# Writing out the eight groups of a layer on every engine in a local-attention pipeline

## The chip, the cores and the metric

The kernel runs on one core of a Trainium2 chip. The metric is the device time of one execution in microseconds (us). Five engines work side by side, each with an instruction stream of its own: TensorE (PE in the profile, its weight loads PEld), VectorE (DVE), ScalarE (ACT), GpSimd (POOL) and SyncE (SP), which here issues the DMAs. They wait for each other through semaphores alone.

## The reference

The reference runs four blocks over x of 4 batches, 1024 tokens, 128 channels, each followed by a layer norm. The change touches only the last block, a local stack of six layers:

```
for i in range(DEPTH):
    x = attn_layer(shift_tokens(x), Wqkv[i], q_scale[i], k_scale[i], Wo[i]) + x
    x = ffn_layer(shift_tokens(x), ln_g[i], ln_b[i], W1[i], b1[i], W2[i], b2[i]) + x
```

`attn_layer` makes queries, keys and values of 16 heads of 64, normalises and rotates queries and keys, and lets each window of 32 tokens attend to itself and to the window before. `ffn_layer` is a layer norm and a gated feed-forward.

## The kernel before

The kernel works through four stages, A to D, one after the other; `local_stack` (stage D) is the last block of the reference. It takes the tokens in tiles of 128. Four tiles make a group (`q` from 0 to 3 in the code), eight groups (`u`, `NCH` of them) a layer, six layers (`l`) the stack: 48 groups, 192 tiles. The order of the work is written by hand for each engine; what one engine does in one group is the body of a loop, and the engines run through 48 such bodies. Semaphore thresholds are computed with `count(kind, g, q, u)` from the group number `g = NCH * l + u`, which lies in a register as long as `l` or `u` is a loop variable.

On TensorE a tile is: two mask matmuls (`put_masks`, L1681), 64 small matmuls that weigh the values of the tile before (`weigh`, L1703), 64 small matmuls for the scores (`make_scores`, L1689), then by the table `ORDER` the values (L1649), queries and keys (L1656), transposes (L1660), and last the output projection `W` (`project`, L1676). The feed-forward of the group before is woven in: its centre and variance in `q = 1`, its up-projections in `q = 2` (L1724, L1726), its down-projection in `q = 3` (L1730). The masks wait for the banks that ScalarE's squares of the keys leave (`bank_free`); the weighing waits for the transposed probabilities that ScalarE copies out of PSUM (`D_probs_t`) and for the values that SP's DMAs put in place (`stage_values`).

VectorE scales what was weighed (`take_outs`, L1970), takes row maxima and sums (L1953 to L1964), rotates queries and keys (`rope`, L1927 to L1929), sums squares (L1934) and adds the results (`add_x`, L1976). ScalarE squares, exponentiates and copies. GpSimd makes the norms' reciprocal roots (`finish`, L1619 to L1625), SP moves windows between buffers.

The loops before are nested, over layers and over groups:

```
with pe.Fori(0, LAYERS) as l:
    with pe.Fori(0, NCH) as u:
        g = NCH * l + u
```

So it is on TensorE (L1767, L1768), ScalarE (L1889, L1890) and GpSimd (L1635, L1636). VectorE loops over seven groups and has the eighth written out (L2050, L2051); SP has the first and the eighth written out and loops over the six between (L1603, L1605).

Of the kernel before, what the change touches and what calls it, by code (L numbers as in the profile page):

```python
# [27 lines left out]
NCH = B * S // CH  # L28
# [1341 lines left out]
def local_stack(nc, x, w, consts):  # L1370
# [16 lines left out]
    with ExitStack() as ctx:  # L1387
# [97 lines left out]
        def in_batch(u):  # L1485

            return u % 2
# [13 lines left out]
        with nc.Block() as block:  # L1501
            @block.sync
            def _(sp):
                for tile, name in ((mask, "mask"), (ident16, "ident16")):
                    sp.dma_start(tile[:], w[name]).then_inc(loaded, 16)
                sp.wait_ge(loaded, 16 * LOADS)
# [17 lines left out]
        def _(sp):  # L1524
# [76 lines left out]
            sp.wait_ge(act_took, FIRST.index(V1) + 1)  # L1601
            stage_values(0)
            with sp.Fori(0, LAYERS) as l:  # L1603
                group(l, 0, first=True)
                with sp.Fori(1, NCH - 1) as u:  # L1605
                    group(l, u)
                group(l, NCH - 1, last=True)
            sp.wait_ge(dve_took, count("dve", "last", None, W))
            stage(x_chunk, xb, chunk_column(NCH - 1), CH, chunk_staged)

        @block.gpsimd
        def _(pool):
            def finish(m, roped_at, turned_at):

                for which in range(2):
                    pool.wait_ge(dve_took, roped_at[which])
                    if turned_at:
                        pool.wait_ge(unit, turned_at[which])
                    pool.tensor_tensor(roped[:, which, :], by_cos[:, which, :], by_sin[:, which, :], ALU.add).then_inc(cos_sin_added, 1)  # L1619
                    pool.wait_ge(clamped, 2 * m + which + 1)  # L1620
                    pool.tensor_tensor(rnorm[:, which, :], norm2_c[:, which, :], consts["minus_half"][:, 0:H], ALU.pow).then_inc(rnorm_made, 1)  # L1621
                    heads = roped[:, which, :].rearrange("p (h d) -> p h d", d=DH)
                    pool.wait_ge(cos_sin_added, MADE_CREDIT + 2 * m + which + 1)
                    pool.wait_ge(rnorm_made, MADE_CREDIT + 2 * m + which + 1)
                    pool.tensor_tensor(heads, heads, rnorm[:, which, :].unsqueeze(2).to_broadcast([P, H, DH]), ALU.mult).then_inc(qk_normed, 1)  # L1625

            def power(at):
                pool.wait_ge(dve_took, at)
                pool.tensor_tensor(rstd[:], var_eps[:], consts["minus_half"][:, 0:4], ALU.pow).then_inc(rstd_ready, 1)

            pool.sem_inc(cos_sin_added, MADE_CREDIT)
            pool.sem_inc(rnorm_made, MADE_CREDIT)
            finish(0, (2, 4), None)
            finish(1, (6, 8 + PER_GROUP["dve"]), (FIRST.index(QT1) + 1, FIRST.index(KT1) + 1))
            with pool.Fori(0, LAYERS) as l:  # L1635
                with pool.Fori(0, NCH) as u:  # L1636
                    g = NCH * l + u
                    for q in range(4):
                        finish(4 * g + q + 2, (count("dve", g, q, Q1), count("dve", g, q, K1)), (count("unit", g, q, QT1), count("unit", g, q, KT1)))
                        if q == 1:  # L1640
                            power(count("dve", g, 1, VAR))
            power(count("dve", "last", None, VAR))

        @block.tensor
        def _(pe):
# [119 lines left out]
            pe.wait_ge(dve_took, TOOK_FIRST["dve"] + PER_GROUP["dve"])  # L1765
            pe.wait_ge(out_loaded, 16)
            with pe.Fori(0, LAYERS) as l:  # L1767
                with pe.Fori(0, NCH) as u:  # L1768
                    g = NCH * l + u
                    layer_ahead = l + (u + 1) // NCH  # L1770
                    layer_behind = l + (u + NCH - 1) // NCH
                    for q in range(4):
                        p = q % 2
                        n = 4 * g + q
                        for v in (M0, M1):
                            bank_free(g, q, v)
                        put_masks(4 * in_batch(u) + q)
                        pe.wait_ge(act_took, count("act", g - (q == 0), (q - 1) % 4, PT1))
                        pe.wait_ge(values_staged, 128 * (n + 1))
                        for v in (E0, E1):  # L1780
                            bank_free(g, q, v)
                        weigh(1 - p)
                        pe.wait_ge(keys_staged, 32 * (n + 1))
                        for half in range(2):
                            make_scores(half, p)
                        for v in ORDER[q]:
                            bank = BANKS[q][v]
                            bank_free(g, q, v)
                            if v in (V0, V1):
                                if q == 3 and v == V0:  # L1790
                                    pe.wait_ge(v_loaded, 16 * (layer_ahead + 1))
                                values_unit(v, 1 - p, bank)
                            elif v in ROPED:
                                if v == Q0:
                                    pe.wait_ge(tile_staged[p], 32 * (2 * g + (q - p) // 2 + 2))
                                    if q == 2:
                                        pe.wait_ge(q_loaded, 48 * (layer_ahead + 1))
                                if q == 2 and v == K0:
                                    pe.wait_ge(k_loaded, 48 * (layer_ahead + 1))
                                roped_unit(v, p, bank)  # L1800
                            elif v in (QT0, QT1, KT0, KT1):
                                turn_queries_or_keys(v, n + 1, bank)
                            elif v in (O0, O1):
                                turn_outs(v, n, bank)
                            elif v in (PT0, PT1):
                                turn_probs(v, n, bank)
                            elif v == W:
                                if q == 1:
                                    pe.wait_ge(out_loaded, 16 * (l + 2))
                                project(g, q, bank)  # L1810
                            else:
                                if v == G0:
                                    pe.wait_ge(ffn_loaded, 48 * (layer_behind + 1))
                                feed_forward(v, g, q, bank)
# [19 lines left out]
        def _(act):  # L1834
# [52 lines left out]
                take(u, FIRST_TILE[n], 0, 4 + n % RING, n + 1, len(before), PER_GROUP["act"] if n == len(FIRST) - 1 else 0)  # L1887
            prime(ACT.Exp)
            with act.Fori(0, LAYERS) as l:  # L1889
                with act.Fori(0, NCH) as u:  # L1890
                    g = NCH * l + u
                    layer_behind = l + (u + NCH - 1) // NCH
                    for q in range(4):
# [23 lines left out]
        def _(dve):  # L1917
# [130 lines left out]
                    if u in (Q1, K1):  # L2048
                        clamp(ROPED.index(u) // 2, FIRST_TILE[n])
            with dve.Fori(0, LAYERS) as l:  # L2050
                with dve.Fori(0, NCH - 1) as u:  # L2051
                    group(l, u)
                group(l, NCH - 1, last=True)
            take_outs(4 * N_GROUPS)
            last = lambda u: (LAST_BANK[u], count("unit", "last", None, u))
            add_x(chunk_column(NCH - 1) + 3 * P, *last(W))
# [101 lines left out]
```

## Time and profile before

| what | us |
| --- | --- |
| median of three timed runs | 7519.84 (7519.41 to 7522.08) |
| the profiled execution, its own time | 7507.56 |
| its span, first to last instruction | 7505.8 |
| TensorE busy in the span | 6795.0 (91%) |
| VectorE busy | 4951.0 (66%) |
| ScalarE busy | 4000.8 (53%) |
| GpSimd busy | 3189.1 (42%) |

The span lies 1.8 us inside the execution's own time, and that execution lies 12.3 us under the median of the timed runs. Busy shares are means over four stages with different limits; TensorE's matmuls are pipelined and their ends are modelled, so its 91% does not say how close it is to its peak. The loop of stage D runs from 3614.5 to 7438.5 us of the span.

### The profile page before, as it was taken

Reading aid. Unit: us, or ns where it says so; the run is one execution under the profiler, and the core shown is the slowest. Engines: PE = TensorE matmul, PEld = TensorE weight load, DVE = VectorE, ACT = ScalarE, POOL = GpSimd, SP = SyncE. Lnnn points to the kernel's source line nnn. Section 1 sums busy time; section 2 is a strip of 40 time slices with the busy share of each in tenths; the row PEclk is TensorE's granted clock in tenths of the full one; section 3 lists DMA queues with packets and bytes.
Section 4 is the critical chain, followed back from the end, with each engine's and each line's share of the span. In section 5 each row is a group of like instructions: output and inputs, shape, how many; then the busy total and the mean of one; then the engine's idle time right before and its main releaser. Section 6 shows DMA issues by size and latency. Waiting matters only on the chain. (4 is left out here: it accounts for less than half of the span.)

```text
span 7505.8 us, 161360 instructions
## 1 busy us (share of the span) xinstructions
PE 6795.0 (91%) x55494; PEld 3973.4 (53%) x55494; DVE 4951.0 (66%) x10360; ACT 4000.8 (53%) x7175; POOL 3189.1 (42%) x1555
## 2 busy tenths in 40 slices
PE   7999989989989999998799899998989989998998
PEld 3444444444544434443466666666666666666665
DVE  5667666766543355554677777777777777777775
ACT  3445444544423334444566666666666656666664
POOL 1101111011100001111677777767777777777775
PEclk9999999999989979998899999999999999999999
DMA  0000000000000000000212212222121122112122
GB/s 33 4 1 1 4 1 2 3 1 1 23 0 0 8 1 1 1 1 2 61 39 44 59 43 44 55 46 44 41 63 42 42 56 48 41 43 62 39 44 55
DMA packets 334341, 206.60 MB, mean 28 GB/s; under 512 B 240520, under 2 KB 268848, under 8 KB 333248
## 3 DMA queue, kind: packets, MB, share of 16 engines
q1 hardware_dynamic: 333632, 196.17, 11.1%
q8 instruction: 565, 9.26, 0.5%
q14 instruction: 144, 1.18, 0.1%
HBM read 39.70 MB, written 2.10 MB: 6 GB/s over the span
## 5 line engine op out<-in xcount | busy, mean ns | idle before, releaser
L1619 POOL TENSOR_TENSOR D_roped<-D_by_cos,D_by_sin 128x1024 f32<-128x1024 f32 x388 | 917.4, 2364 | 1025.5 <-DVE D_by_sin L1929 1021.7
L1621 POOL TENSOR_TENSOR D_rnorm<-D_norm_c,const_minus_half 128x16 f32<-128x16 f32 x388 | 1133.5, 2921 | 0.0
L1880 ACT ACTIVATE D_probs<-D_probs 128x512 f32<-128x512 f32 x384 | 241.7, 630 | 1089.9 <-DVE D_probs L1955 1085.2
L488 DVE TENSOR_REDUCE A_att_part_max<-A_psum 128x1 f32<-128x512 f32 x1024 | 660.5, 685 | 193.4 <-PE A_psum L372 193.1
L1625 POOL TENSOR_TENSOR D_roped<-D_roped,D_rnorm 128x1024 f32<-128x1024 f32 x388 | 737.9, 1902 | 59.2 <-POOL D_rnorm L1621 10.5
L478 POOL TENSOR_TENSOR A_att_inverse_wide<-A_att_inverse,A_att_one 128x512 f32<-128x512 f32 x64 | 66.5, 1039 | 1530.3 <-DVE A_att_inverse L499 1530.3
L381 PEld LDWEIGHTS A_psum<-const_ident,A_att_probs 128*128 128x128 f32 x4096 | 442.7, 142 | 428.2 <-issue 258.4
L1934 DVE TENSOR_REDUCE D_norm<-D_square 128x8 f32<-128x512 f32 x776 | 527.2, 679 | 200.5 <-ACT D_square L1866 200.5
L1866 ACT ACTIVATE D_square<-D_psum 128x512 f32<-128x512 f32 x776 | 467.5, 602 | 298.7 <-DVE D_by_sin L1929 179.7
L446 ACT ACTIVATE A_att_probs<-A_psum,A_att_neg_max 128x1024 f32<-128x1024 f32 x512 | 565.7, 1110 | 92.9 <-DVE A_att_neg_max L493 92.9
L449 ACT ACTIVATE A_att_probs_t<-A_psum 128x512 f32<-128x512 f32 x512 | 304.8, 595 | 581.0 <-PE A_psum L381 581.0
L381 PE MATMUL A_psum<-const_ident,A_att_probs 128*128 128x128 f32 x4096 | 570.4, 281 | 33.8 <-DVE A_att_probs_t L432 20.3
L372 PE MATMUL A_psum<-A_k_all,A_q_all 64*128 64x512 f32 x2048 | 527.7, 635 | 47.2 <-ACT A_att_probs L446 41.7
L1206 ACT ACTIVATE C_probs<-C_psum 128x512 f32<-128x512 f32 (+3 forms) x768 | 336.7, 491 | 414.6 <-PE C_psum L1122 413.9
L1927 DVE TENSOR_TENSOR D_by_cos<-D_psum,D_table 128x512 f32<-128x512 f32 x776 | 531.1, 684 | 38.6 <-issue 10.5
L432 DVE COPY A_att_probs_t<-A_psum 128x512 f32<-128x512 f32 x512 | 353.9, 691 | 283.0 <-PE A_psum L381 281.0
L1970 DVE TENSOR_TENSOR D_outs<-D_psum,D_inverse 128x512 f32<-128x512 f32 x386 | 266.8, 691 | 393.8 <-PE D_psum L1703 382.9
L395 PE MATMUL A_psum<-A_att_probs_t,A_v_all 128*64 128x512 f32 x2048 | 499.6, 613 | 0.0
L1703 PE MATMUL D_psum<-D_values,D_probs_t 128*32 128x128 f32 x12352 | 434.2, 294 | 69.5 <-ACT D_probs_t L1866 54.1
L1112 PE MATMUL C_psum<-C_keys,C_queries 32*128 32x512 f32 (+3 forms) x1536 | 448.1, 548 | 33.9 <-DVE C_part_max L1287 24.7
L1122 PE MATMUL C_psum<-C_shifted,C_keys 32*128 32x512 f32 (+3 forms) x1536 | 451.6, 535 | 11.9 <-ACT C_probs L1206 11.8
L1703 PEld LDWEIGHTS D_psum<-D_values,D_probs_t 128*32 128x32 f32 x12352 | 368.0, 118 | 173.7 <-ACT D_probs_t L1866 123.6
(262 smaller groups left out, 13829.7 us busy)
## 6 DMA issues: line engine op xcount, KB each, us to landing
D_values<-D_values SPq DMA_DIRECT2D x1544, 64.0 KB, 2.0
D_k_t<-D_k_t SPq DMA_DIRECT2D x386, 64.0 KB, 2.3
D_x_chunk<-D_xb SPq DMA_DIRECT2D x98, 128.0 KB, 2.3
D_x_tile<-D_xa SPq DMA_DIRECT2D x390, 32.0 KB, 1.8
D_table<-local_rotary SPq DMA_DIRECT2D x14, 640.0 KB, 7.3
B_w<-gated_w SPq DMA_DIRECT2D x2, 2048.0 KB, 10.4
D_q_w<-local_qkv SPq DMA_DIRECT2D x7, 512.0 KB, 3.3
D_k_w<-local_qkv SPq DMA_DIRECT2D x7, 512.0 KB, 5.6
```

The costliest lines, as they stand in the source:

```text
L372: pe.matmul(self.scores[h][:, c * CH:(c + 1) * CH], q(h, t), k(h, t, c), start=True, stop=True).then_inc(self.scored, 1)
L381: mm = pe.transpose(self.turned[part][:, kt * P:(kt + 1) * P], self.probs[:, t % 2, h, at:at + P], self.ident)
L395: mm = pe.matmul(self.out[h * 64:(h + 1) * 64, :], values(h, kt), self.probs_t[:, g, h, kt, :], start=(kt == 0), stop=(kt == NT - 1))
L446: act.activation(self.probs[:, t % 2, h, :], self.scores[h], ACT.Exp, bias=self.neg_max[:, h:h + 1], accum_out=self.sums[:, g, h, t % 4:t ...
L488: dve.tensor_reduce(self.part_max[:, h, c:c + 1], self.scores[h][:, c * CH:(c + 1) * CH], AX.X, ALU.max).then_inc(self.part_maxed, 1)
L1619: pool.tensor_tensor(roped[:, which, :], by_cos[:, which, :], by_sin[:, which, :], ALU.add).then_inc(cos_sin_added, 1)
L1621: pool.tensor_tensor(rnorm[:, which, :], norm2_c[:, which, :], consts["minus_half"][:, 0:H], ALU.pow).then_inc(rnorm_made, 1)
L1625: pool.tensor_tensor(heads, heads, rnorm[:, which, :].unsqueeze(2).to_broadcast([P, H, DH]), ALU.mult).then_inc(qk_normed, 1)
L1703: mm = pe.matmul(weighed_bank(half)[windows[w], at:at + P], probs_t[:, g, windows[w]], values[:, p, w, :, g, :], start=True, stop=True)
L1866: act.activation(dst, src, func).then_inc(act_took, 1 + credit)
L1927: dve.tensor_tensor(cos_out, src, tab(0, 0, DH), ALU.mult)
L1934: dve.tensor_reduce(norm2[:, n // 2, (n % 2) * 8:(n % 2) * 8 + 8, 0:1].rearrange("p h o -> p (h o)"), square[:, n % 2, :].rearrange("p (h ...
```

## The change

On each of the five engines the loop over the eight groups of a layer becomes a Python loop, so that the instructions of eight groups stand one after the other; the hardware loop over the six layers stays. On VectorE and SP the parts that were already written out join the rest. Names and the computation are the same; lines move up by two to three (mask L1681 to L1679, weighing L1703 to L1701, projection L1676 to L1674, layer loop L1767 to L1765).

```
             with sp.Fori(0, LAYERS) as l:
-                group(l, 0, first=True)
-                with sp.Fori(1, NCH - 1) as u:
-                    group(l, u)
-                group(l, NCH - 1, last=True)
+                for u in range(NCH):
+                    group(l, u, first=u == 0, last=u == NCH - 1)
...
             with pool.Fori(0, LAYERS) as l:
-                with pool.Fori(0, NCH) as u:
+                for u in range(NCH):
...
             with pe.Fori(0, LAYERS) as l:
-                with pe.Fori(0, NCH) as u:
+                for u in range(NCH):
                     g = NCH * l + u
...
             with act.Fori(0, LAYERS) as l:
-                with act.Fori(0, NCH) as u:
+                for u in range(NCH):
...
             with dve.Fori(0, LAYERS) as l:
-                with dve.Fori(0, NCH - 1) as u:
-                    group(l, u)
-                group(l, NCH - 1, last=True)
+                for u in range(NCH):
+                    group(l, u, last=u == NCH - 1)
```

TensorE's order before, at the end of a group (`q = 3`): the probabilities' transposes, the projection, the two loops' ends, and the weighing that follows the last layer.

```order
L1660 MATMUL D_psum<-const_ident,D_probs 128x128 x4
L1743 REGISTER_ALU
L1676 MATMUL D_psum<-D_outs_t,D_out_w 128x128 x8
L1768 REGISTER_ALU
L1768 COMPARE_AND_BRANCH
L1767 REGISTER_ALU
L1767 COMPARE_AND_BRANCH
L1703 MATMUL D_psum<-D_values,D_probs_t 32x128 x32
```

From L1768 it jumps back to the start of the body, where the masks of the next group stand:

```order
L1768 ISA
L1743 REGISTER_ALU
L1681 ISA
L1681 MATMUL D_psum<-D_mask,D_ident 128x512 x2
L1778 REGISTER_ALU
L1779 ISA
L1743 REGISTER_ALU x2
L1703 MATMUL D_psum<-D_values,D_probs_t 32x128 x32
```

The same place in the change, between the first and the second group of a layer:

```order
L1658 MATMUL D_psum<-const_ident,D_probs 128x128 x4
L1741 REGISTER_ALU
L1674 MATMUL D_psum<-D_outs_t,D_out_w 128x128 x8
L1741 REGISTER_ALU x2
L1679 MATMUL D_psum<-D_mask,D_ident 128x512 x2
L1776 REGISTER_ALU
L1777 ISA
L1741 REGISTER_ALU x2
L1701 MATMUL D_psum<-D_values,D_probs_t 32x128 x32
```

Between projection and masks the branch and two register operations (ISA) are gone; the register additions for the thresholds stay. This place comes 42 times in the six layers; six times, at the end of a layer, the branch of the layer loop stands in it.

VectorE's order before, in the first tile of the looped groups, from the reciprocal to the first rotation of the queries:

```order
L1964 RECIPROCAL D_inverse<-D_sums 128x16
L1920 ISA
L1921 ISA
L1927 ISA
L1927 TENSOR_TENSOR D_by_cos<-D_psum,D_table 128x512
L1928 ISA
L1928 TENSOR_TENSOR D_by_sin<-D_psum,D_table 128x8x32
L1929 ISA
L1929 TENSOR_TENSOR D_by_sin<-D_psum,D_table 128x8x32
```

The same place in the change:

```order
L1962 RECIPROCAL D_inverse<-D_sums 128x16
L1918 ISA
L1919 ISA
L1925 TENSOR_TENSOR D_by_cos<-D_psum,D_table 128x512
L1926 TENSOR_TENSOR D_by_sin<-D_psum,D_table 128x8x32
L1927 TENSOR_TENSOR D_by_sin<-D_psum,D_table 128x8x32
```

The three register operations that computed the place in the rotation table are gone; the two for the thresholds stay.

## Rows read from the trace of the kernel before

**Rows 1.** Windows (stage C, D's loop, group): length; PE, PEld, DVE, ACT, POOL; clock.

```profile
2600.00:3540.00 940.00, 876.52 (x5366) 386.31 (x5365) 515.11 (x1858) 392.77 (x859) 121.67 (x168) 0.93 0.01 3
3614.50:7438.50 3824.00, 3449.30 (x38768) 2371.07 (x38769) 2871.43 (x5684) 2416.15 (x4269) 2780.70 (x1200) 0.98 0.21 48
...
5369.94:5450.00 80.06, 70.82 (x809) 48.55 (x810) 60.14 (x120) 50.37 (x89) 59.86 (x27) 1.00 0.19 41
```

**Rows 2.** TensorE's waits in stage D's loop: us in total, times, longest us.

```profile
PE D_psum L1681 <- ACT D_square L1866: 107.8, 96, 2.0
PE D_psum L1681 <- issue: 98.3, 47, 2.8
...
PE D_psum L1649 <- issue: 5.7, 6, 1.3
```

**Rows 3.** Branches of four loops: ns minimum/median/maximum, first and last start in us.

```profile
L1768 PEldq COMPARE_BRANCH  x48: 79/3490/4039, 3691.1 to 7438.5; - x48
...
L2051 DVEq COMPARE_BRANCH  x42: 50/56/68, 3693.5 to 7358.8; - x42
...
L606 PEldq COMPARE_BRANCH  x4: 83/3540/3792, 549.3 to 2017.1; - x4
...
L899 PEldq COMPARE_BRANCH  x4: 83/228/244, 2221.9 to 2590.2; - x4
```

**Rows 4.** One group boundary: its branch, then the timeline.

```profile
L1768 PEldq COMPARE_BRANCH  x1: 3413/3413/3413, 5367.5 to 5367.5; - x1
...
5367.59 1.95 PE L1676 MATMUL D_psum<-D_outs_t,D_out_w 128*128 128x128 f32 x16
5368.52 1.08 ACT L1866 ACTIVATE D_probs_t<-D_psum 128x512 f32<-128x512 f32 x2
...
5371.44 0.60 PE L1681 MATMUL D_psum<-D_mask,D_ident 128*128 x2 [1.89 <-issue]
...
5371.97 1.72 PE L1703 MATMUL D_psum<-D_values,D_probs_t 128*32 128x128 f32 x53
5373.11 0.69 DVE L1970 TENSOR_TENSOR D_outs<-D_psum,D_inverse 128x512 f32<-128x512 f32 x1 [2.58 <-PE D_psum L1703]
...
5375.71 1.90 POOL L1625 TENSOR_TENSOR D_roped<-D_roped,D_rnorm 128x1024 f32<-128x1024 f32 x1
...
5383.41 0.82 PE L1660 MATMUL D_psum<-const_ident,D_roped 128*128 128x128 f32 x6
```

**Rows 5.** Windows from the output projection to the end of the weighing.

```profile
3693.13:3699.62 6.49, 4.39 (x79) 3.50 (x83) 1.66 (x4) 0.06 (x1) 6.35 (x4) 0.74 0.30 95
3772.68:3778.46 5.78, 2.88 (x79) 2.19 (x83) 1.66 (x4) 0.06 (x1) 5.78 (x3) 1.00 0.01 3
...
sum 243.06, PE 143.28 PEld 113.47 DVE 69.65 ACT 2.50 POOL 240.98; mean PE 3.41 PEld 2.70 DVE 1.66 ACT 0.06 POOL 5.74
...
sum 32.01, PE 18.86 PEld 14.66 DVE 6.71 ACT 0.00 POOL 31.29; mean PE 3.77 PEld 2.93 DVE 1.34 ACT 0.00 POOL 6.26
...
sum 115.38, PE 112.66 PEld 94.10 DVE 47.17 ACT 6.39 POOL 104.84; mean PE 2.35 PEld 1.96 DVE 0.98 ACT 0.13 POOL 2.18
...
5548.75:5554.88 6.13, 3.65 (x73) 3.17 (x77) 3.08 (x7) 2.73 (x6) 5.99 (x4) 0.81 0.29 60
...
sum 252.60, PE 136.40 PEld 113.05 DVE 144.70 ACT 128.23 POOL 245.72; mean PE 2.84 PEld 2.36 DVE 3.01 ACT 2.67 POOL 5.12
```

**Rows 6.** VectorE's jump back in stage A, once.

```profile
L665 DVEq COMPARE_BRANCH  x1: 63/63/63, 1527.7 to 1527.7; - x1
L665 DVEq FUSED_REGOPS  x1: 85/85/85, 1530.5 to 1530.5; - x1
```

**Rows 7.** VectorE's longest unexplained wait in stage C.

```profile
DVE C_values L1264 <- issue: 1.7, 1, 1.7
```

**Rows 8.** VectorE's waits in the loop of stage D.

```profile
DVE D_by_cos L1927 <- issue: 6.5, 35, 0.2
```

**Rows 9.** DMA queues in the loop of stage D.

```profile
q8 instruction: 430, 7.05, 0.8%
```

## The prediction

> **What bounds the kernel now.** I read the windows by stage first. The loop of stage D takes 3824.0 us, half of the span, and no engine in it is full: TensorE is busy for 3449.30, VectorE for 2871.43, GpSimd for 2780.70 [rows 1]. So waits set the time, and the list of TensorE's waits shows where: nearly all of them stand ahead of the masks (L1681), the first work of a tile. 107.8 us in 96 of them were ended by ScalarE's squares of the keys, which follow VectorE's rotation: there TensorE waits for the chain weighing, VectorE, ScalarE, masks. The other big one, 98.3 us in 47 waits, is put down to "issue": nothing that the profile shows ended it [rows 2]. There are 48 groups, so 47 boundaries between groups; that count is the lead.
>
> The rows of the branch at TensorE's loop end name it. Its 48 executions have a median of 3490 ns; the 79 ns at the other end belong to a loop that is left and not repeated. VectorE's branch takes 56 ns at the same place. TensorE itself knows both kinds: the loop of stage A at L606 takes 3540 ns, the short loop of stage B at L899 takes 228 ns [rows 3]. So a jump back is not dear in itself, it is dear where the body is long: one group is 809 matmuls and 810 weight loads [rows 1]. In the loop the instruction queue moved 430 packets and 7.05 MB, some 9 packets a group [rows 9]; the body is loaded anew each time round.
>
> One boundary in order of time shows that nothing else holds the masks up. The projection ends at 5367.59 + 1.95 = 5369.54. ScalarE has copied the probabilities by 5368.52 + 1.08 = 5369.60. The branch began at 5367.5, while the projection still ran, and took 3.41 us; the masks start at 5371.44 after 1.89 us of idling. Then a second loss follows: of the 64 weighing matmuls only 53 stand in the first piece, 5371.97 to 5373.69 [rows 4].
>
> To see the whole loss I cut, for each boundary, the stretch from the end of the projection to the end of the weighing. The 42 boundaries inside a layer sum to 243.06 us, or 5.787 us each; the first two of them show that it is long with the clock at the upper level all through (1.00, 2.4 GHz: 5.78 us) and longer where part of it was granted at the lower (mean 0.74: 6.49 us). ScalarE is busy for 2.50 us in all 42 together, so TensorE isn't waiting for it. The five at a layer's end sum to 32.01 us, 6.40 each. The same stretch ahead of the fourth tile of a group, where no branch stands and nothing is waited for, sums to 115.38 us over 48, 2.404 each [rows 5].
>
> **What the change does, and its cost.** (1) 42 of TensorE's branches go. What should stand in their place is the stretch ahead of the fourth tile, since at both places ScalarE is already done. That is 5.787 - 2.404 = 3.383 us each, 142.1 us in all. If only the idling went and the slow weighing stayed, it would be 98.3 / 47 = 2.09 us each, 88 us. I take 142, because the hole in the weighing and the lower clock both follow the branch and are missing ahead of the fourth tile.
>
> Does an earlier start last? After the weighing VectorE begins with its outputs; at the boundary shown it had waited 2.58 us for TensorE. In the 42 stretches it is busy for 69.65 / 42 = 1.66 us of 5.79, so it is free to start earlier. GpSimd ends the keys' norm of the next tile at 5375.71 + 1.90 = 5377.61; TensorE turns those keys at 5383.41, so 5.8 us lie between, more than the 3.4 that are gained [rows 4, 5]. The next wait, ahead of the second tile, is the chain through VectorE and ScalarE that starts with the weighing; it moves as a whole.
>
> (2) VectorE's register operations for the rotation table go. The trace has 35 waits of issue ahead of the first rotation, 6.5 us in all [rows 8], and these lie on the chain that ends TensorE's next wait. The gain is between 0 and 6.5; I take 6. The threshold additions stay on every engine. TensorE's two removed operations ahead of the masks lie in the stretches of (1) and are counted there.
>
> (3) Five layer boundaries keep their branch on TensorE: 6.40 us each, as before. New is that VectorE, ScalarE, GpSimd and SP now also jump back over a long body. In stage A VectorE did that: its branch came at 1527.7, the next instruction of its sequencer at 1530.5, 2.8 us later [rows 6]. At the end of a layer VectorE is busy for 1.34 of 6.40 us [rows 5], so the idle 5 us cover it: nothing. Uncovered it would be 5 x 2.8 = 14 us.
>
> (4) Every engine now runs through eight groups of straight code. For VectorE the nearest stretch is stage C: 1858 instructions, and one unexplained wait of 1.7 us [rows 1, 7]. By that share 5684 instructions would have 5.2 us of them, at most; most fall where VectorE waits anyway. I take nothing. TensorE ran through 5366 matmuls there. In its loop body 6 holes of 5.7 us in all stand at the values (L1649) [rows 2]; they stay.
>
> The sum is 142 + 6 = 148 us. Of the profiled execution, 7507.56 with a span of 7505.8, it leaves 7359.6. The median of the timed runs, 7519.84, lies 12.3 us above that execution; I carry this over: 7519.84 - 148 = 7372 us, 2.0% less.
>
> A rule of the Trainium skill speaks for far less. Advanced Engine Details and Errata, section Control Flow Timing, gives about 108 ns for a compare-and-branch; by it 42 branches are worth 4.5 us, an estimate from that page. The row with 3490 ns decides on this engine; VectorE's 56 ns are of the page's size.
>
> **The rivals.**
>
> *Clawed back by the clock.* Ahead of the second tile TensorE also idles, and some of these stretches fall to the lower clock: 6.13 us in the one shown (mean 0.81), against a mean of 252.60 / 48 = 5.26 [rows 5]. If the branch's idling is gone and the drop comes at this place instead in nearly every group, it costs 48 x 0.87 = 42 us, and about as much again in the scores and values behind it: 7372 + 84 = 7456 at most, 7414 with the weighing alone. For it: the drops follow idling, and the idling of the second tile stays. Against it: that idling is no longer than before.
>
> *Hidden anyway.* The branch stall hides a wait that comes out when it is gone, of the kind that ScalarE's squares end ahead of other tiles [rows 2]; the time stays at 7520. Against it: ScalarE's 2.50 us in 243.06.
>
> *Slower: straight code outruns its loading.* In a group four tiles each run masks, weighing and scores in a rush. Before, the code came round in the same place each time; now it stands in eight copies, each cut differently into packets. If each rush then stalls as at L1649, 5.7 / 6 = 0.95 us, 192 of them cost 182 us, and the time is 7372 + 182 = 7554. It decides from 148 / 192 = 0.77 us a rush. For it: such holes exist. Against it: 6 in 48 groups, though the body crosses some 9 packets a group [rows 2, 9], and in stage C the same engine has none worth a row.
> On this the Trainium skill, Runtime: NRT & Kernel Launch, section Instruction fetch mechanics, says that the sequencer loads the next block while the current one executes, so that crossing into it is mostly hidden, and that a taken branch out of the loaded window must wait for its target. The trace agrees on the branch, with 3490 ns, and on the crossings as far as those 6 holes go. By the same section TensorE's buffer holds 2,048 instructions, more than the 1,619 matmuls and loads of a group, and the jump back would be cheap; there the 3490 ns say otherwise.
>
> **How the numbers follow.** Forecast as summed: 0.73, with a range of its own from 7345 to 7400. Below: ahead of the second tile TensorE is busy for 136.40 / 48 = 2.84 us, ahead of the fourth, with the same work, for 112.66 / 48 = 2.35 [rows 5]; the 0.49 us are the lower clock's, 24 us in 48 groups, and may go with the branch. Above: 14 us of (3), 5 of (4), and ten more drops of the clock at 0.87. Clawed back in good part, or only 88 us gained (7432): 0.15. Hidden anyway: 0.05. Slower: 0.07. The range for 8 in 10 is 7345 to 7445: it takes in the forecast and most of the second case. About 0.2%, 15 us, is what a measurement of this kernel tells from no change. Faster by more than that: 0.88; within it: 0.05; slower: 0.07.
>
> **What would show it.** Right: TensorE has no more branch at the end of a group, only six at the end of a layer; the issue waits ahead of the masks fall from 47 to about 5; the 42 stretches sum to about 101 us in place of 243; VectorE's wait for the weighing shrinks by as much; a group takes about 3.4 us less. For (2), no more issue waits ahead of L1925. Wrong: issue waits at other lines of TensorE, or on VectorE or ScalarE, in a steady beat; or the waits for ScalarE ahead of the masks grow by what the branch gave up; or more low-clock stretches than before.

## The result, and the profile after

The changed kernel takes 7322.54 us (median of four runs, 7319.24 to 7332.85) against 7519.62 for the kernel before: a ratio of 0.9741, interval [0.9724, 0.9758], 197 us less. The forecast was 7372, its range 7345 to 7445: the sign and the main mechanism were right, the size was 50 us short, and the time lies 22 us below the range. The profiled execution took 7323.65 us with a span of 7321.9, so the span is 183.9 us shorter.

The branch first: TensorE's branch at a group's end is gone, and the six of the loop over layers stay. The columns are those of [rows 3].

```profile
L1765 PEldq COMPARE_BRANCH  x6: 83/3582/3892, 4213.5 to 7255.5; - x6
```

The boundary between two groups, in order of time, answers to [rows 4]:

```profile
5200.85 1.95 PE L1674 MATMUL D_psum<-D_outs_t,D_out_w 128*128 128x128 f32 x16
...
5201.56 1.08 ACT L1864 ACTIVATE D_probs_t<-D_psum 128x512 f32<-128x512 f32 x2
...
5202.64 0.59 PE L1679 MATMUL D_psum<-D_mask,D_ident 128*128 128x512 bf16 x2
...
5203.16 1.96 PE L1701 MATMUL D_psum<-D_values,D_probs_t 128*32 128x128 f32 x64
...
5204.31 0.69 DVE L1968 TENSOR_TENSOR D_outs<-D_psum,D_inverse 128x512 f32<-128x512 f32 x1 [0.84 <-PE D_psum L1701]
```

The masks follow the projection at once and all 64 weighing matmuls stand in one piece: the idling and the hole behind it went together. VectorE waits 0.84 us for the weighing here, where it had waited 2.58. Also to be seen is a thing that comes back below: the probabilities are copied at 5201.56 + 1.08 = 5202.64, the moment at which the masks start.

The sums over the stretches from projection to weighing, in the order of [rows 5] (the 42 inside a layer, the five at its end, the 48 ahead of the fourth tile, the 48 ahead of the second):

```profile
sum 97.29, PE 97.29 PEld 82.15 DVE 56.94 ACT 0.00 POOL 97.29; mean PE 2.32 PEld 1.96 DVE 1.36 ACT 0.00 POOL 2.32
...
sum 29.05, PE 18.07 PEld 14.74 DVE 6.78 ACT 0.00 POOL 28.64; mean PE 3.61 PEld 2.95 DVE 1.36 ACT 0.00 POOL 5.73
...
sum 114.21, PE 111.58 PEld 93.93 DVE 47.22 ACT 3.53 POOL 103.67; mean PE 2.32 PEld 1.96 DVE 0.98 ACT 0.07 POOL 2.16
...
sum 228.05, PE 125.46 PEld 101.97 DVE 127.62 ACT 114.76 POOL 221.13; mean PE 2.61 PEld 2.12 DVE 2.66 ACT 2.39 POOL 4.61
```

In the 42, TensorE is now busy for the whole 97.29 us: 243.06 - 97.29 = 145.8 us gained, 142 foretold. None of them has a lowered clock (a mean granted clock below 1.00) any more, where 18 had before. The surprise stands ahead of the second tile, where no jump was removed: 252.60 - 228.05 = 24.6 us. The waits show the same, with the columns of [rows 2] for TensorE's and one of VectorE's:

```profile
PE D_psum L1679 <- ACT D_square L1864: 84.5, 96, 1.7
...
PE D_psum L1679 <- issue: 9.4, 5, 2.1
...
PE D_psum L1687 <- issue: 2.6, 8, 0.7
```

```profile
DVE D_outs L1968 <- PE D_psum L1701: 270.2, 288, 4.7
```

Issue ahead of the masks went from 98.3 us in 47 waits to 9.4 in five, one for each layer's end. The wait that ScalarE's squares end did not take over what the branch gave up; it shrank, from 107.8 to 84.5. VectorE's wait for the weighing was 381.6 us before. The window of the loop and, below it, the queue that [rows 9] showed, against [rows 1, 9]:

```profile
3614.00:7252.00 3638.00, 3380.63 (x38687) 2322.91 (x38680) 2850.01 (x5675) 2415.58 (x4264) 2775.98 (x1197) 1.00 0.22 50
```

```profile
q8 instruction: 340, 5.57, 0.7%
```

This queue moved 340 packets in place of 430. So straight code is loaded too, some seven packets a group; what is gone is a surplus of 90, about two for each of the 42 jumps. All loading together did not shrink: the second instruction queue, below before and after, went from 0.27 MB to 1.94.

```profile
q14 instruction: 33, 0.27, 0.0%
```

```profile
q14 instruction: 237, 1.94, 0.2%
```

The mean granted clock of the loop is 1.00 where it was 0.98.

**Where the 183.9 us are.** The rows of the mask matmuls, of before and then of after, give the first and the last start; the last is the second of two matmuls of a tile.

```profile
L1681 PE MATMUL D_psum<-D_mask,D_ident x384: 379/379/634, 3614.5 to 7422.6; 128*128 x192
```

```profile
L1679 PE MATMUL D_psum<-D_mask,D_ident x384: 379/379/634, 3609.2 to 7239.7; 128*128 128x512 bf16 x192
```

Counted between the first matmuls of the first and the last tile, stage D fell from 3807.9 us to 3630.2: 177.7. Of these the 42 stretches hold 145.8, those ahead of the second tile 24.6, the five at a layer's end 3.0, those ahead of the fourth tile 1.2, those ahead of the third nothing (165.60 and 165.59), and about 3 are spread. Stages A to C, whose code is the same, ended 5.3 us earlier (3614.5 and 3609.2), the tail gave 0.9.

### The profile page after: what moved, and what is told of

It reads as the page before. It is cut to its first block and busy times, and to the rows that moved or that the text cites. A ratio compares the mean times of both kernels' runs of the same rounds, so it can differ in the third digit from the quotient of the medians.

```text
span 7321.9 us, 158672 instructions
## 1 busy us (share of the span) xinstructions
PE 6728.4 (92%) x55494; PEld 3927.1 (54%) x55494; DVE 4934.4 (67%) x10360; ACT 4003.5 (55%) x7175; POOL 3192.8 (44%) x1555
## 5 line engine op out<-in xcount | busy, mean ns | idle before, releaser
L1925 DVE TENSOR_TENSOR D_by_cos<-D_psum,D_table 128x512 f32<-128x512 f32 x776 | 531.5, 685 | 6.8 <-issue 4.1
L1701 PE MATMUL D_psum<-D_values,D_probs_t 128*32 128x128 f32 x12352 | 387.0, 278 | 66.0 <-ACT D_probs_t L1864 63.6
L1284 DVE TENSOR_REDUCE C_part_max<-C_psum 128x1 f32<-128x512 f32 (+3 forms) x640 | 325.8, 527 | 156.5 <-PE C_psum L1112 154.7
```

What stands on the lines that cost most here:

```text
L1925: dve.tensor_tensor(cos_out, src, tab(0, 0, DH), ALU.mult)
```

## The experiments

Each timing is a ratio to the kernel before in interleaved runs on the same chip. "In-layer", "layer", "second" and "fourth" are the four sums above; "loop" is the time between the first mask matmuls of the first and of the last tile of stage D. The sums and the loop come from one profiled execution each; those of the kernel before and of its repeat lie 11 us apart in the loop. No edit changes the results; the fillers write a tile that nobody reads.

| kernel | timed us | ratio [95%] | loop | in-layer | layer | second |
|---|---|---|---|---|---|---|
| before | 7519.62 | 1 | 3807.9 | 243.06 | 32.01 | 252.60 |
| change | 7322.54 | 0.9741 [0.9724, 0.9758] | 3630.2 | 97.29 | 29.05 | 228.05 |
| TensorE alone | 7370.76 | 0.9810 [0.9797, 0.9823] | 3661.8 | 98.53 | 26.22 | 249.90 |
| VectorE alone | 7483.49 | 0.9963 [0.9950, 0.9977] | 3781.2 | 248.97 | 33.98 | 228.36 |
| all but TensorE | 7483.81 | 0.9964 [0.9951, 0.9978] | 3787.3 | 251.96 | 35.37 | 228.64 |
| before, again | 7508.35 | 0.9997 [0.9988, 1.0006] | 3819.3 | 246.37 | 31.90 | 255.31 |
| change, again | 7324.49 | 0.9758 [0.9742, 0.9774] | 3626.4 | 97.26 | 27.36 | 229.93 |
| change, TensorE's layers too | 7300.74 | 0.9728 [0.9711, 0.9745] | 3615.3 | 97.28 | 11.57 | 231.98 |
| VectorE over pairs | 7487.49 | 0.9973 [0.9963, 0.9983] | 3785.2 | 250.11 | 32.43 | 231.71 |
| change, near jumps | 7333.39 | 0.9767 [0.9751, 0.9783] | 3630.9 | 97.27 | 28.51 | 234.07 |
| change, TensorE over pairs | 7399.96 | 0.9855 [0.9837, 0.9874] | 3697.4 | 159.14 | 31.50 | 229.31 |
| all layers written out | 7256.18 | 0.9660 [0.9644, 0.9677] | 3561.8 | 97.22 | 11.57 | 199.81 |

**TensorE alone, and VectorE alone.** The first kernel takes the change's one line for TensorE, the second its three for VectorE.

```diff
-                with pe.Fori(0, NCH) as u:
+                for u in range(NCH):
```

```diff
-                with dve.Fori(0, NCH - 1) as u:
-                    group(l, u)
-                group(l, NCH - 1, last=True)
+                for u in range(NCH):
+                    group(l, u, last=u == NCH - 1)
```

> Only TensorE's eight groups are written out; the other four engines keep their loops. Theory (TensorE's own jump back to a far target is what cost): the 42 stretches inside a layer fall from 243 to about 97 us as in the change, and with the clock drops ahead of the second tile gone the time is about 155 to 170 us under the kernel before, ratio 0.977 to 0.980. Rival (the engines' loops matter together, and the jump shows only since others loop too): less than 100 us. Rival (VectorE's register operations are most of what the forecast missed): ahead of the second tile the stretch stays above 5.0 us here.

> Only VectorE's loop is written out. Theory (the chain of the first tile is shorter by 0.29 us, 48 times): about 14 us faster, ratio 0.9975 to 0.9985, and TensorE's wait for ScalarE's squares ahead of the second tile falls from 1.9 to about 1.6 us. Forecast as on record: 6 us, 0.9992. Rival (hidden by TensorE's stall at the group's end): no change at all.

The two parts come apart. TensorE alone takes the in-layer sum to 98.53 and leaves the second tile's at 249.90; VectorE alone leaves the first at 248.97 and takes the second to 228.36. Their loops gain 146.1 and 26.7 us, together 172.8 of the change's 177.7; as timed they give 144 and 28, together 172, where the repeat of the change below gives 181. TensorE alone stayed short of its expected ratio of 0.977 to 0.980, as the rival with a stretch above 5.0 us came (249.90 / 48 = 5.21); VectorE alone gave twice the 14 us expected. The clock's part did not go as expected either: of the 48 stretches ahead of the second tile 12 had a lowered clock before, and with TensorE alone 10 still have it; with VectorE alone two have. So the drops there do not follow TensorE's branch. At the boundaries inside a layer, where VectorE alone leaves the branch, they did not become fewer: 21 of 42, against 18 before and 24 in its repeat below.

VectorE's share is 28 us as timed (0.37% of 7519.62), where 6 were foretold. The row of costs of the first rotation says where they lay; it has the busy time, the mean, and behind the bar the idle time with its releasers, before and then with VectorE alone.

```profile
L1927 DVE TENSOR_TENSOR D_by_cos<-D_psum,D_table 128x512 f32<-128x512 f32 x776 | 531.1, 684 | 38.6 <-issue 10.5 <-DVE D_table L1946 2.0 <-PE D_psum L1660 1.6
```

```profile
L1927 DVE TENSOR_TENSOR D_by_cos<-D_psum,D_table 128x512 f32<-128x512 f32 x776 | 532.1, 686 | 7.2 <-issue 4.4 <-DVE D_table L1946 2.4 <-PE D_psum L1656 0.2
```

VectorE idled for 38.6 us ahead of that line, not for 6.5: the named releasers hold 14.1 of it, 3.9 of these one wait ahead of the loop, and the rest is mostly in pieces too short for the list of waits. Not all of it lies on the chain that TensorE waits for. Summed by tile, 12.6 us stand in the 48 first tiles, 7.9 ahead of the queries' first rotation and 4.8 ahead of the keys', where the list shows nothing; with VectorE alone written out all of them are gone. The second, third and fourth tiles have 6 to 8 us each, and the stretches that follow them got at most 1.1 us shorter.

**All but TensorE.**

```diff
-                for u in range(NCH):
+                with pe.Fori(0, NCH) as u:
```

(against the change, on TensorE only)

> VectorE, ScalarE, GpSimd and SP written out, TensorE keeps its loop. Theory: the three others bring nothing, so this equals the kernel with VectorE alone within 4 us, about 14 us faster than before. Rival (the 50 us by which the change beat the forecast come from these engines): 40 us or more faster.

SP, GpSimd and ScalarE written out add nothing to VectorE as long as TensorE keeps its loop: 0.9964 and 0.9963. TensorE and VectorE without the other three were not run.

**Both kernels once more.** No edit.

> The kernel before, unchanged. It tells whether the 12 us between its profiled execution and the median of its timed runs belong to the kernel. Theory (that one execution was an odd one): the new profiled execution lies within 5 us of the median, about 7519. Rival (being profiled makes this kernel 12 us faster): it lies near 7507 again.

> The changed kernel, unchanged, for comparison on the same chip. By the loops' own times in the traces (3807.9 before, 3630.2 after) the change is worth 178 us, by the medians on record 197. Theory (stages A to C scatter by some 15 us from one execution to the next and the first set's kernel before fell high): 175 to 200 us faster here, ratio 0.974 to 0.977, and the loop of stage D within 4 us of 3630. Rival (the change also makes something outside the loop faster): stages A to C end below 3595 in the trace.

The changed kernel came within 2 us of its first time. The kernel before spread from 7490.78 to 7529 over its timed runs, and its stages A to C, always the same code, ended between 3595.4 and 3623.7 us in the traces of this study. The 12.3 us by which the profiled execution lay below the median were part of that scatter, not a fixed distance; the changed kernel's median lies 1.1 us below its profiled execution.

**Is it VectorE's jump, or its registers?** This kernel keeps VectorE's loop, but over pairs of groups, so that the place in the rotation table (`in_batch(u)`, which only tells odd from even) is a constant.

```diff
-            def group(l, u, last=False):
+            def group(l, u, last=False, parity=None):
+                row = in_batch(u) if parity is None else parity
...
-                        rope(v, n + 2, 4 * in_batch(u) + q + 2, bank[v], at(v))
+                        rope(v, n + 2, 4 * row + q + 2, bank[v], at(v))
...
-                with dve.Fori(0, NCH - 1) as u:
-                    group(l, u)
+                with dve.Fori(0, NCH // 2 - 1) as v:
+                    group(l, 2 * v, parity=0)
+                    group(l, 2 * v + 1, parity=1)
```

> The kernel before with VectorE's loop over three pairs of groups and the fourth pair written out: the place in the rotation table becomes a constant, the loop and its jump stay (three instead of seven a layer). Theory (the register operations for the table are what VectorE gained by): as with VectorE alone written out, 20 to 30 us faster, and the idle time ahead of the first rotation falls from 38.6 to below 12 us. Rival (the straight code or the missing branch did it): less than 10 us.

```profile
sum 231.71, PE 128.51 PEld 105.29 DVE 131.71 ACT 115.17 POOL 224.83; mean PE 2.68 PEld 2.19 DVE 2.74 ACT 2.40 POOL 4.68
```

With the loop still there, 0.9973 and a second sum of 231.71: most of the effect, 20 us as timed. 43 of the 48 stretches have the upper clock all through, and each of them takes 4.67 to 4.77 us; the other five have a lowered clock. The idle time ahead of L1927 fell to 7.3 us. So the register operations ahead of the rotation make the stretch long, not the jump. The trace of before had shown it too. In it VectorE has the eighth group of a layer written out, and the stretches ahead of the second tile of groups 14 to 16, where the last is an eighth one, read:

```profile
4670.23:4675.24 5.01, 2.56 (x75) 2.08 (x78) 3.05 (x7) 2.70 (x6) 4.87 (x3) 1.00 0.11 26
4749.78:4755.69 5.91, 3.42 (x73) 2.94 (x77) 3.09 (x7) 2.74 (x6) 5.77 (x4) 0.84 0.22 50
4830.83:4835.51 4.68, 2.56 (x74) 2.07 (x78) 2.64 (x6) 2.38 (x5) 4.54 (x3) 1.00 0.23 55
```

A looped group needs 5.01 us at the upper clock, a written-out one 4.69 in the mean (4.68 to 4.73 in five of the six; the sixth has a lowered clock), as most groups do in the change (4.70 or 4.71). That is 0.32 us in 42 groups, 13.4 us, close to the 12.6 us of idling. The other 11 us are the clock's: TensorE is busy in these stretches for 136.40 us before and 125.46 after with the same work, and 12 of them had a lowered clock before, two after (the middle row is one, 0.84: 0.9 us longer).

**A known delay put back.** If that chain sets the time, a filler on VectorE in the first tile of a group, ahead of the rotation, brings the loss back; in the fourth tile, where nothing waits, it should cost nothing.

```diff
+        filler = sb("filler", [P, 8, DH])
...
+                    if q == 0:
+                        dve.tensor_tensor(filler[:], table[:, 0, 0:8, :], table[:, 1, 0:8, :], ALU.mult)
```

A first pair had a small filler, a `tensor_scalar` of 128x128 that took 163 ns, in `q == 0` and in `q == 3`:

> The change, with one extra small operation on VectorE (128 x 128, about 0.2 to 0.3 us) in the first tile of each group, ahead of the first rotation, where the register operations stood before. Theory (that chain is the one that TensorE waits for ahead of the second tile, and a longer wait there also lets the clock drop): the waits ahead of the second tile grow by the operation's time, 48 times, and the low-clock stretches there rise from 2 to about 12: 10 to 25 us slower than the change. Rival (VectorE has room): no change.

> The change, with the same extra operation in the fourth tile of each group. Theory (TensorE's own work of the down-projection ends last there, ScalarE's squares are done 5 us earlier): nothing, within 4 us of the change. Rival (VectorE's total work sets the time): as slow as with the operation in the first tile.

7330.62 us and 7327.19, with loops of 3626.4 and 3626.8: nothing in either place, where 10 to 25 us were expected in the first. In the first tile the filler started before the reciprocal's recorded end, and the rotation began 0.25 us behind the reciprocal's start in place of 0.22. It hardly delayed the chain, so this pair says nothing on the theory. The large one takes 0.63 us and moves the rotation by 0.5:

> As the extra operation in the first tile, but with 128 x 512 elements, 0.6 to 0.7 us, more than the 0.25 us that already lie between reciprocal and rotation. Theory (that chain ends TensorE's wait ahead of the second tile, and a longer wait there lets the clock drop more often): the waits ahead of the second tile grow by 0.4 to 0.6 us each, 20 to 29 us, low-clock stretches there rise from 3 to above 10, 25 to 45 us slower than the change. Rival (VectorE has room there): within 6 us of the change.

> The same larger operation in the fourth tile. Theory (nothing waits for VectorE at the end of that tile): within 6 us of the change. Rival (VectorE's total work sets the time): as slow as in the first tile.

In `q == 0`: 7373.95 us, 0.9810 [0.9784, 0.9837]. Its row, TensorE's wait, and of the stretches ahead of the second tile two and the sum:

```profile
L2014 DVE TENSOR_TENSOR D_filler<-D_table x48: 627/628/629, 3623.5 to 7224.6; 128x512 f32<-128x512 f32 x48
```

```profile
PE D_psum L1680 <- ACT D_square L1865: 97.1, 96, 1.8
```

```profile
5852.50:5857.46 4.96, 2.56 (x74) 2.07 (x78) 2.92 (x7) 2.66 (x6) 4.82 (x3) 1.00 0.18 40
5927.94:5934.04 6.10, 3.70 (x72) 3.21 (x76) 2.92 (x7) 2.65 (x6) 5.96 (x4) 0.80 0.20 44
...
sum 252.37, PE 137.00 PEld 113.65 DVE 140.47 ACT 127.60 POOL 245.46; mean PE 2.85 PEld 2.37 DVE 2.93 ACT 2.66 POOL 5.11
```

All that VectorE alone had gained is lost again: the sum is back at 252.37 (252.60 before), the stretch at the upper clock at 4.96, and 12 of 48 have a lowered clock where the change has two. 0.25 us more of chain and ten more drops make 24 us. The loop is 39 us longer than in the repeated change, 22 of them in this sum (229.93 there); the other 17 stand outside these stretches.

In `q == 3`: 7351.58 us, 0.9780 [0.9762, 0.9797], where nothing was expected. That expectation was wrong. The sum of the 42 in-layer stretches and the list of TensorE's waits have the place:

```profile
sum 110.19, PE 100.22 PEld 82.38 DVE 75.78 ACT 13.54 POOL 110.19; mean PE 2.39 PEld 1.96 DVE 1.80 ACT 0.32 POOL 2.62
```

```profile
PE D_psum L1702 <- issue: 12.3, 46, 0.8
```

Once the branch is gone, the probabilities are ready just when the masks start, as the boundary shown above has it. A delay of VectorE in the fourth tile shifts ScalarE's copy past them (it ends 0.50 us behind their start, 0.01 in the change; medians of the 42), and the weighing waits at nearly every boundary: ScalarE is busy for 13.54 us of these stretches, where it had nothing to do in the change. That is 13 of the 23 us by which the loop is longer than in the repeated change. Another 5 stand ahead of the second tile (235.39 us), where eight stretches have a lowered clock in place of three, though TensorE idles there no longer than in the change. In the kernel before, TensorE was held there for 3.4 us by its branch; that the same filler costs nothing in it was not tried.

**What a jump of TensorE costs, and why.** Two kernels on the change: a loop of two near jumps at the end of every group but the last, and TensorE's groups in a loop over four pairs.

```diff
+                    if u < NCH - 1:
+                        with pe.Fori(0, 2):
+                            pe.wait_ge(out_loaded, 16)
```

```diff
-                for u in range(NCH):
+                with pe.Fori(0, NCH // 2) as part:
+                  for w_ in range(2):
+                    u = 2 * part + w_
...
-                        put_masks(4 * in_batch(u) + q)
+                        put_masks(4 * in_batch(w_) + q)
```

> The change, with a tiny loop of two rounds round a wait that is long satisfied, on TensorE between projection and masks of every group but the last of a layer: 42 jumps back of a few instructions. Theory (only a jump to code that is no longer loaded costs): each branch takes about 0.23 us of the sequencer as at L899, which runs ahead, so the 42 stretches stay below 115 us and the time within 10 us of the change. Rival (any jump empties what TensorE has queued): 42 times 2 to 3.4 us, 85 to 143 us slower than the change.

> The change, but TensorE loops over four pairs of groups in a layer: 18 jumps come back, over a body twice as long as before. Theory (each jump costs the same, as its target is loaded anew, whatever the length): 18 x 3.4 = 61 us slower than the change, about 7385, and the 42 stretches sum to about 97 + 61 = 158 us. Rival (a longer body costs more to come back to): twice that, 120 us. Rival (VectorE and the others written out hide a part): 40 us or less.

The rows of the branch in the one and in the other, and the in-layer sum of the other:

```profile
L1814 PEldq COMPARE_BRANCH  x84: 76/142/365, 3692.2 to 7184.7; - x84
```

```profile
L1766 PEldq COMPARE_BRANCH  x24: 79/3597/3947, 3772.6 to 7335.6; - x24
```

```profile
sum 159.14, PE 115.85 PEld 93.77 DVE 57.01 ACT 0.00 POOL 158.22; mean PE 2.76 PEld 2.23 DVE 1.36 ACT 0.00 POOL 3.77
```

Of the 84 near branches 42 leave the small loop, 76 ns each, and 42 jump back, 207 to 365 ns with a median of 218; the 142 of the row lies halfway between the two groups and is the time of neither. They leave the in-layer sum at 97.27. The kernel took 9 us more than the repeated change on the same chip, 4 of them ahead of the second tile, where six stretches had a lowered clock in place of three. The 18 far ones inside a layer cost (159.14 - 97.29) / 18 = 3.44 us each, the 42 of before (243.06 - 97.29) / 42 = 3.47: a body twice as long costs the same, and the price goes by the number of jumps. The time rose by 75 us over the repeated change; 62 of them stand in this sum. The packets of q8 go with TensorE's jumps as well. Counted between the first and the last mask they are 428 before and with VectorE alone, 338 with TensorE alone and in the change, and 380 here: 42 more for 18 jumps.

**The loop over layers too.** First TensorE's alone, then every engine's; then TensorE's with VectorE's, and with ScalarE's.

```diff
-            with pe.Fori(0, LAYERS) as l:
+            for l in range(LAYERS):
```

(and the same line for `sp`, `pool`, `act`, `dve` where written out)

> The change, and on TensorE the loop over layers is written out too: no branch and no register addition is left on TensorE in stage D; the other engines keep the layer loop. Theory: the five stretches at a layer's end fall from 29 to about 12 us, so 17 us faster than the change, or 20 with the slower scores behind them; at most 5 us more from the additions. Rival (other engines' jumps at the layer's end then hold TensorE up): the five stretches stay over 20 us. Rival (six layers of straight code outrun their loading): new issue waits inside groups, slower than the change.

> No loop at all in stage D: the layers are written out on all five engines as well. Theory: as with TensorE's layers alone, about 7300, and up to 10 us less, since no register operation is left on VectorE's chain either. Rival (so much straight code on five queues at once delays the loading): slower than the change.

> The change, with the layers written out on TensorE and VectorE. Theory (what the full writing out had beyond TensorE's layers, 54 us of the loop, are the register additions for thresholds on VectorE's chain): near the full one, 7256 to 7275. Rival (it is ScalarE's additions): near TensorE's layers alone, about 7300.

> The change, with the layers written out on TensorE and ScalarE. Theory: near TensorE's layers alone, about 7300. Rival: near the full one, 7256 to 7275.

With TensorE's, the layer sum falls from 27.36 to 11.57, or 2.31 us a boundary, as inside a layer, though the other engines still jump there. That of the third tiles falls too, from 165.6 to 152.7; TensorE computes no threshold any more, which fits, but was not tried apart. The drops of the clock ahead of the second tile rise from three to 12 and keep that sum up, though. With all engines the second sum falls to 199.81, and the time of 7256.18 us lies 44 us below TensorE's layers alone, where 10 at most were expected. Which engine does that, the last two tell: 7267.65 us (0.9665 [0.9649, 0.9681]) with VectorE's, 7300.9 (0.9712 [0.9696, 0.9728]) with ScalarE's; the sum of each:

```profile
sum 203.42, PE 122.26 PEld 100.06 DVE 117.72 ACT 105.39 POOL 196.50; mean PE 2.55 PEld 2.08 DVE 2.45 ACT 2.20 POOL 4.09
```

```profile
sum 227.08, PE 137.76 PEld 114.70 DVE 127.60 ACT 113.57 POOL 220.16; mean PE 2.87 PEld 2.39 DVE 2.66 ACT 2.37 POOL 4.59
```

With VectorE's layers a stretch at the upper clock takes 4.24 us (median) in place of 4.44 with TensorE's alone, in all 48 groups and not only at the layers' ends, and no stretch has a lowered clock, where 12 had. With ScalarE's it is 4.37, and ten have. So VectorE's threshold additions, which the change leaves in, lie on the same chain; ScalarE's weigh little there. The version without any loop in stage D takes 7256.18 us (7249.87 to 7263.09) and beats both kernels: another 0.9% below the change.

## Why the prediction was right, and where it failed

- **Term (1), the 42 jumps: right.** 142 foretold by the stretch ahead of the fourth tile, 145.8 found; alone on TensorE, 146.1 in the loop. The 88 us of the other bound are excluded, since the hole in the weighing went with the branch. The stretch came to 97.29 / 42 = 2.316 us instead of 2.404.
- **Term (2), VectorE's register operations: this step failed.** It took the 35 waits of [rows 8] for all that these operations cost, 6.5 us, and wrote 6.5 as the upper bound. Alone on VectorE the edit is worth 28 us timed and 26.7 in the loop. Two things were left out. The list holds only the longer waits: 12.6 us of idling stood on the chain in the first tiles, the keys' part of it in no row of the list, and by the groups already written out the chain is worth 0.32 us a group, 13.4 in all. And the granted clock gave another 11 in the stretches: it fell in 12 of the 48 with the operations and in two without. The forecast saw the 24 us of low clock in [rows 5] and put them down to the branch as a possible extra; TensorE alone left 10 of the 12 drops in place, VectorE alone two, and the large filler brought 12 back, so they go with VectorE's chain. Why this length of wait brings more of them stays open.
- **Term (3), layer boundaries at nothing: right.** 3.0 us were gained, none lost. The other engines' new far jumps are hidden: with TensorE's layers alone written out, they still jump and the five stretches sum to 11.57 us.
- **Term (4), straight code at nothing: right.** No stall of loading comes at a beat; the holes at the values (5.7 us in [rows 2]) are gone from the list, and eight at the scores, 2.6 us together, are new (one of 0.2 us in the repeat).
- **The waits.** That nearly all of TensorE's waits stand ahead of the masks was too strong: they hold 211 of the 379 us in its list, and 81 stand ahead of the up-projections (L1724). No term hung on it.
- **The base.** The 12.3 us between the profiled execution and the median were carried over and did not recur. Of the 50 us, 13 are this (12.3 and the 1.1 by which the changed kernel's median lies below its profiled execution), 19 are term (2) in the stretches, 4 term (1), 5 stages A to C; the rest is in small pieces.
- **The rivals.** "Hidden anyway" and the slower one didn't come. "Clawed back by the clock" had the place right and the sign wrong: the low-clock stretches fell from 12 to two. The experiment with the filler shows that its price is real when the wait is made longer.
- **What would show it.** For term (1) the branch, the 47 waits and the 42 sums came as written. VectorE's wait for the weighing fell by 111 us, less than the stretches gave, and a group takes 3.7 us less (3807.9 and 3630.2 over the 47.75 groups between the marks), where 3.4 were named. For (2), the issue waits ahead of L1925 fell from 35 to none in the loop; that sign came and hid that the gain was four times the term.

The Trainium skill, Runtime: NRT & Kernel Launch, section Instruction fetch mechanics, has crossings into the next block mostly hidden and a taken branch out of the loaded window waiting for its target. The runs agree on both: with all layers written out, one issue wait of 0.5 us is left on TensorE's matmuls in 48 groups of straight code; a near jump back took 0.22 us, a far one 3.4 us with bodies of one and of two groups. The same section calls the instruction buffer a FIFO that is refilled in sequence, block by block, so the cheap jump that the prediction read from its 2,048 instructions does not follow from it.

## What to carry to other kernels

Look at the branch rows of each engine's loop: a jump back over a long body that TensorE waits on is worth its full stretch, to be priced by the same stretch at a place without a jump. On an engine that others wait for, price register arithmetic by all the idle time ahead of the instructions behind it, short pieces too, in the tile whose chain is waited for: here 12.6 us, where the list of waits had 6.5 and the costs over all tiles 38.6. Better still, look for a place in the trace where the loop is already written out, and compare the stretches. Remove a stall and the next thing has its old slack no more; here the probabilities came just in time.

## What the runs showed of the hardware

- TensorE's jump back held it for 3.4 us of stretch with bodies of one and of two groups alike; a jump back over a few instructions took 0.22 us (median) of the sequencer's time and nothing of the stretch.
- Taking TensorE's jumps away took about two packets of code loading for each of them; straight code went on being loaded, some seven packets a group, without a wait that recurs.
- How often the clock fell below the upper level in the 48 stretches ahead of the second tile went with VectorE's register operations: 10 to 14 times with them (before, its repeat, TensorE alone), one to six without (VectorE alone, all but TensorE, VectorE over pairs, the change, its repeat, and the change with near jumps, with TensorE over pairs or with a small filler), 12 times with the large filler in their place. TensorE's mean idling there does not order the runs by itself. 1.89 and 1.77 us gave 12, 1.61 gave two, 1.40 and 1.32 none; but 1.63 gave 12 with TensorE's layers alone, and 1.50 gave two and three in the change and its repeat, but eight with the large filler in the fourth tile. What decides was not found.
- One kernel's time scatters by 38 us (7490.8 to 7529), and identical code in stages A to C by 28 us, so that a forecast made from one profiled execution is uncertain by that much before any term is priced.
